# An interaction-network tower on one core: the route of layer 2's sums to the top layers, and the halving of tile 126

**Profiler page.** How to read it: one execution, slowest core, us unless ns; L and a number is a source line. 1 busy time by engine, 2 the same in 40 slices (tenths; PEclk the granted TensorE clock), 3 DMA queues, 4 the chain that set the end, 5 groups by cost and what they waited for, 6 DMA issues and landing times.

```text
span 863.3 us, 13937 instructions
## 1 busy us (share of the span) xinstructions
PE 854.4 (99%) x3583; PEld 672.2 (78%) x3583; DVE 778.2 (90%) x2392; ACT 680.4 (79%) x2231; POOL 655.3 (76%) x677
## 2 busy tenths in 40 slices
PE   8999999999999999999999999999999999999998
PEld 3777787777778777777877777787777778777866
DVE  4889999999999999999999999999999999999952
ACT  3778888888888888888888888888888888888832
POOL 5577788888887888778788877778878878866740
PEclk9999999999999999999999999999999999999988
DMA  5878866668677666777666687766668776664500
GB/s 168 200 201 197 199 133 139 158 161 185 163 170 151 135 157 162 182 165 181 146 131 153 162 182 167 178 151 131 150 158 185 168 178 137 139 145 93 99 6 0
DMA packets 54949, 130.86 MB, mean 152 GB/s; under 512 B 8020, under 2 KB 18996, under 8 KB 54869
## 3 DMA queue, kind: packets, MB, share of 16 engines
q0 software_dynamic: 22240, 68.17, 42.9%
q1 hardware_dynamic: 31090, 59.13, 22.4%
q10 hardware_dynamic: 1539, 2.67, 0.9%
HBM read 59.69 MB, written 4.20 MB: 74 GB/s over the span
## 4 chain that ended last, share of the span: by engine, by line
PE 96%; DMA 2%; DVE 1%; POOL 0%; ACT 0%; issue 0%; SPq 0%; ACTq 0%
PE t_act L784 13%; PE t_act L786 13%; PE t_act L785 13%; PE t_dve L784 13%; PE t_dve L786 13%; PE t_dve L785 13%; PE acc L751 7%; PE acc L756 5%; PE t_act L794 1%; PE acc L760 1%; DMA x_rows<-emb 1%; PE t_dve L805 1%; PE t_dve L841 1%; PE t_act L862 0%; PE t_dve L855 0%; DVE prod L577 0%
## 5 line engine op out<-in xcount | busy, mean ns | idle before, releaser
L420 ACT ACTIVATE prod<-t_act,weigh 128x128 f32<-128x128 f32 x2048 | 576.5, 373 | 101.5 <-PE t_act L786 96.6
L577 DVE SCALAR_TENSOR_TENSOR prod<-t_dve,weigh,prod 128x128 f32<-128x128 f32 x1792 | 481.5, 342 | 9.4 <-PE t_dve L786 7.4
L303 POOL TENSOR_TENSOR prod<-prod 128x512 f32<-128x512 f32 (+1 forms) x255 | 296.8, 1164 | 19.6 <-DMA prod<-prod 8.8
L784 PE MATMUL t_act<-w_hi,cur_hi 128*128 128x512 f32 x512 | 212.3, 415 | 0.0
L786 PE MATMUL t_act<-w_hi,cur_lo 128*128 128x512 f32 x512 | 199.7, 390 | 0.0
L785 PE MATMUL t_act<-w_lo,cur_hi 128*128 128x512 f32 x512 | 199.6, 390 | 0.0
L784 PE MATMUL t_dve<-w_hi,cur_hi 128*128 128x512 f32 x512 | 199.5, 390 | 0.0
L786 PE MATMUL t_dve<-w_hi,cur_lo 128*128 128x512 f32 x512 | 199.3, 389 | 0.0
L785 PE MATMUL t_dve<-w_lo,cur_hi 128*128 128x512 f32 x512 | 199.1, 389 | 0.0
L283 POOL DMA_DIRECT2D prod<-prod x126 | 118.9, 944 | 104.6 <-ACT prod L420 63.2
L264 POOL DMA_INDIRECT emb<-table_dram,all_ids x128 | 163.8, 1279 | 40.0 <-issue 30.0
(11 more groups left out here) (93 smaller groups left out, 572.9 us busy)
## 6 DMA issues: line engine op xcount, KB each, us to landing
prod<-prod POOLq DMA_DIRECT2D x126, 512.0 KB, 5.1
x_shift<-x_rows SPq DMA_DIRECT2D x62, 512.0 KB, 5.9
x_pair<-x_rows SPq DMA_DIRECT2D x94, 128.0 KB, 4.3
x_same<-x_rows SPq DMA_DIRECT2D x31, 256.0 KB, 3.3
x_rows<-emb SPq DMA_DIRECT2D x64, 64.0 KB
w_raw<-w_dram ACTq DMA_DIRECT2D x8, 256.0 KB, 4.1
emb<-table_dram,all_ids POOLq DMA_INDIRECT x128, 2.9
w_raw<-wt_dram SPq DMA_DIRECT2D x2, 512.0 KB, 9.9
```

The lines of the kernel that those rows point to most:

```text
L303: nc.gpsimd.tensor_tensor(src[:, dst, :], src[:, dst, :], src[:, other, :], ALU.add).then_inc(folded, 1)
L420: last = nc.scalar.activation(prod[i][:, HEADS * a + j, :], t_act[n % ARING][:, j * MAPS:(j + 1) * MAPS], ACT.Copy, scale=weigh[p][:, i, h ...
L577: nc.vector.scalar_tensor_tensor(dst, src, w, dst, ALU.mult, ALU.add).then_inc(added, 1)
L784: nc.tensor.matmul(bank[:, :], cur_hi[p][:, cols], w_hi[:, w], start=True, stop=False)
```

**Timings so far.**

- median of 3 runs: 865.25 us (864.55 to 865.81)
- profiled execution: 865.07 us, its span 863.3 us, mean granted clock 0.992
- busy, share of the span: PE 99%, DVE 90%, ACT 79%, POOL 76%
- chain of waits, by engine: PE 96%, DMA 2%, DVE 1%

**Computes.**

```python
e = stack([tbl_f[ids[:, f]] for f in range(32)], axis=1)         # 512 x 32 x 32
prev, outs = e, []
for W in (filter_0, filter_1):                                   # 128 maps each
    z = einsum('bhd,bmd->bhmd', e, prev)                         # h*m products per (b, d)
    prev = relu(einsum('bpd,pn->bnd', z.reshape(b, h * m, d), W[0]))
    outs.append(prev)
h = concatenate([concatenate(outs, axis=1).sum(-1), dense_ctx], axis=1)   # 512 x 272
h = maximum(h @ W_top1 + b_top1, 0)                              # 512
h = maximum(h @ W_top2 + b_top2, 0)                              # 256
y = h @ W_top3
```

**Patch.** The sums are first multiplied by a mask (`own`, 1 where the partition belongs to quarter q) into a copy with four columns per sum (`set_apart2`), so that one selection matrix serves all quarters: 4 products in place of 16. The sums of chunks 0 to 29 are copied in the last chunk after its first tile, and moved directly after layer 2's last product; those of chunks 30 and 31 follow at the end. The result stands in `acc1` in place of `t_act[0]`. The 8 unread products go away. The top layer's products with layer 1's sums wait for one bank each in place of all. `top_ctx(2)` and `top_ctx(3)` come later. Tile 126 is halved by a transfer like the other tiles.

```diff
+EARLY2 = CHUNKS - 2
...
-        pick = w_raw[:, spare:spare + QUARTERS * PICK].rearrange("x (q n) -> x q n", q=QUARTERS)
+        pick = w_raw[:, spare:spare + PICK]
+        own = w_raw[:, spare + PICK:spare + PICK + QUARTERS]
+        apart2 = x_shift[0].rearrange("x h (i c q) -> x h i c q", i=TILES, q=QUARTERS)
...
@@ GpSimd: fold, chunk
-            def fold(c, i, p, halve_here=False):
+            def fold(c, i, p):
...
-                if halve_here:
-                    pool.wait_ge(weighed, A_UPTO[tile + 1])
-                    pool.wait_ge(added, D_UPTO[tile + 1] * HEADS)
-                else:
-                    pool.wait_ge(halved[i % 2], (c * (TILES // 2) + i // 2 + 1) * 16)
-                steps = [(slice(0, half), slice(half, 2 * half))] * halve_here + FOLDS[half]
+                pool.wait_ge(halved[i % 2], (c * (TILES // 2) + i // 2 + 1) * 16)
+                steps = FOLDS[half]
...
-                    here = c == CHUNKS - 1 and i == TILES - 2
-                    if not here:
-                        halve(c, i)
+                    halve(c, i)
...
-                    if here:
-                        fold(c, i, p, halve_here=True)
...
+            fold(CHUNKS - 1, TILES - 2, (CHUNKS - 1) % 2)
@@ ScalarE
-            nc.scalar.activation(pool2_hi, t_act[0][:, :], ACT.Copy).then_inc(pool2_hi_ready, 1)
+            nc.scalar.activation(pool2_hi, acc1[:, :], ACT.Copy).then_inc(pool2_hi_ready, 1)
@@ VectorE
+            def set_apart2(chunks):
+                n = chunks.stop - chunks.start
+                dve.wait_ge(z_ready, (CHUNKS - 1) * 3)
+                dve.wait_ge(pool2_ready, chunks.stop)
+                dve.wait_ge(top_loaded, 16 * 8)
+                nc.vector.tensor_tensor(apart2[:, :, :, chunks, :].rearrange("x h i c q -> x (h i) c q"),
+                                        pool2[:, :, :, chunks].rearrange("x h i c -> x (h i) c")[:, :, :, None]
+                                        .to_broadcast([128, MAPS // DIM * TILES, n, QUARTERS]),
+                                        own[:, None, None, :].to_broadcast([128, MAPS // DIM * TILES, n, QUARTERS]),
+                                        ALU.mult).then_inc(apart2_ready, 1)
...
                 add_tile(c, 0, p)
...
+                if not more1:
+                    set_apart2(slice(0, EARLY2))
...
             sum2(CHUNKS - 1, (CHUNKS - 1) % 2)
+            set_apart2(slice(EARLY2, CHUNKS))
...
-            nc.vector.tensor_tensor(pool2_lo, t_act[0][:, :], pool2_hi.bitcast(fp32), ALU.subtract).then_inc(pool2_lo_ready, 1)
+            nc.vector.tensor_tensor(pool2_lo, acc1[:, :], pool2_hi.bitcast(fp32), ALU.subtract).then_inc(pool2_lo_ready, 1)
@@ TensorE
             def turn_sums(chunks):
-                to = t_act[0].rearrange("n (i c q) -> n i c q", i=TILES, q=QUARTERS)
-                for q in range(QUARTERS):
-                    for h in range(MAPS // DIM):
-                        left = PICK - 128 - h * DIM
-                        last = nc.tensor.matmul(to[:, :, chunks, q], pick[:, q, left:left + 128], pool2[:, h, :, chunks],
-                                                start=h == 0, stop=h == MAPS // DIM - 1)
+                to = acc1.rearrange("n (i c q) -> n i c q", i=TILES, q=QUARTERS)
+                for h in range(MAPS // DIM):
+                    left = PICK - 128 - h * DIM
+                    last = nc.tensor.matmul(to[:, :, chunks, :].rearrange("n i c q -> n i (c q)"), pick[:, left:left + 128],
+                                            apart2[:, h, :, chunks, :].rearrange("x i c q -> x i (c q)"),
+                                            start=h == 0, stop=h == MAPS // DIM - 1)
...
             over_chunks(chunk)
+            pe.wait_ge(cur1_ready, CHUNKS)
+            pe.wait_ge(apart2_ready, 1)
+            turn_sums(slice(0, EARLY2))
             pe.wait_ge(top_loaded, 16 * 8)
...
-                pe.wait_ge(added, D_UPTO[-1] * HEADS)
+                pe.wait_ge(added, (D_UPTO[-1] - DRING + f + 1) * HEADS)
...
-            for f in range(3):
-                top_ctx(f)
+            top_ctx(0)
+            top_ctx(1)
+            pe.wait_ge(apart2_ready, 2)
+            turn_sums(slice(EARLY2, CHUNKS)).then_inc(pool2_turned, 1)
+            top_ctx(2)
             pe.wait_ge(weighed, A_UPTO[-1])
-            pe.wait_ge(pool2_ready, CHUNKS - 1)
-            turn_sums(slice(0, CHUNKS - 1))
-            warm_up(HOLD_UPS, acc1)
-            pe.wait_ge(pool2_ready, CHUNKS)
-            turn_sums(slice(CHUNKS - 1, CHUNKS)).then_inc(pool2_turned, 1)
-            top_ctx(3)
...
                                  stop=True).then_inc(top1_done, 1)
-                if f == 0:
+                if f == 1:
+                    top_ctx(T1 - 1)
                     pool2_upper(T1 - 1)
```

More of the change, by code:

```diff
@@ L163, in dlrm_tower @@
         pool2_ready = sem("pool2_ready")
+        apart2_ready = sem("apart2_ready")
         pool2_turned = sem("pool2_turned")
@@ L241, in top_loads @@
                 sp.dma_start(ctx_sb[:, :], dense).then_inc(top_loaded, 16)
-                sp.dma_start(pick[:, :, :], identity).then_inc(top_loaded, 16)
+                sp.dma_start(w_raw[:, spare:spare + PICK + QUARTERS], identity).then_inc(top_loaded, 16)
                 sp.dma_start(wt1_raw, wt1[0:256, :].rearrange("(k p) n -> p k n", p=128)).then_inc(top_loaded, 16)
@@ L919 @@
     spread = spread.reshape(128, 1 + GROUPS, 128)
-    pick = np.zeros((128, QUARTERS, PICK), np.float32)
+    pick = np.zeros((128, PICK + QUARTERS), np.float32)
     for q in range(QUARTERS):
         for l in range(DIM):
-            pick[q * DIM + l, q, PICK - 128 + l] = 1.0
+            pick[q * DIM + l, [PICK - 128 + l, PICK + q]] = 1.0
     arrays = {
```

**Effect.** Faster: a run takes 1.1% less time than it did.

The kernel after takes 855.50 us (median of 4, 854.95 to 856.80) beside 865.53 for the kernel before in the same runs: a ratio of 0.9888, 95% interval 0.9865 to 0.9911. In a second comparison it took 855.84 us beside 864.54, ratio 0.9903 (0.9885 to 0.9922). The ratios are estimated over all executions and so differ a little from the quotient of the two medians. By the medians it is faster by 8.7 to 10.0 us. The profiled execution took 856.80 us, its span is 855.0 us, and the mean granted clock 0.996.

What follows compares the result with a forecast made beforehand. TensorE bounds the main loop, unchanged until its last chunk, and its queue holds up the tail: ScalarE starts some 9.9 us sooner, less 0.9 us for a later dense-feature product, net about 9 us, so 856.3 us, range 854.2 to 859.3.

Steps and rivals of the forecast that it cites:

- a wait of TensorE's: Tail, layer 2's last sums ready to ScalarE's read: 11.8 us before; ScalarE would start some 9.9 us sooner.
- the transfer for tile 126: Last chunk: the transfer lands about when VectorE's last fold runs, so neither gain nor loss was counted.
- TensorE's queue, not the sums: Tail before: sums ready at 834.1 us, read at 845.9; the 11.8 us between are TensorE's queued work.
- When ScalarE would read: Tail after: ScalarE starts on the moved sums at about 836.0 us, some 9.9 us sooner than 845.9.
- The move of the first 30 chunks: TensorE after layer 2's last product: 4 full-fp32 products of 480 columns, about 3.4 us, from 825.7 to 829.1.
- Which of the two chains would end last: Tail after: last sums ready at 834.6 us, TensorE free between 833.7 and 836; either could end last.
- The unread products: TensorE's tail before: listed among the work filling the 11.8 us between sums and read, without a size of their own.
- The later dense-feature product: Stream behind ScalarE's read: one dense-feature product comes later into it, costing 0.9 us at full clock.
- The 1920-column multiply: VectorE in the last chunk: an estimated 2.3 us, mostly taken up by its idle time.
- the forecast's other terms: Tail: ScalarE's start some 9.9 us sooner, less 0.9 us for a later dense-feature product; net about 9 us gained.
- The clock as the main doubt: TensorE's tail: granted clock uncertain, having been 0.53 after a 1.9 us idle gap and 0.50 in the top layer.
- the strongest way to slower: Tail: clock at half from 826 us to the end doubles moved queue and later dense layers, about 869 us; slower 0.02.

**Why the prediction was right.**

In short, the forecast was 856.3 us, from a wait of TensorE's that would shrink by 9.9 us and one product that would come later; 855.5 was measured. The main cause of the gain is this: in the kernel before, layer 2's last sums lay ready for 11.77 us until TensorE had moved them and ScalarE could read them; after the change it is 1.71 us, 10.1 us less, since little is left in TensorE's queue behind the sums. The mechanism is the one forecast. One term, the transfer for tile 126, was put at nothing and the times speak against that, so that the closeness of the total is in part luck.

- **That TensorE's queue, not the sums, set the end of the kernel before.** Right. In its chain of waits TensorE alone runs from 827.78 to 845.84 us: products with layer 1's sums (the split products) 4.57, dense features 2.77, the move of 31 chunks 5.39, unread products 1.86, the last move 3.47.
- **When ScalarE would read.** The forecast was 836.0 us on the scale of the kernel before. Measured were 836.54 in an execution whose main loop ended 0.76 later, so 835.8. The move of the first 30 chunks was put at 3.4 us and took 3.38, the last at 1.1 and took 1.24.
- **Which of the two chains would end last.** Left open in the forecast (TensorE free between 833.7 and 836). It is VectorE's, which makes the last sums: TensorE idled 0.73 us before the last move.
- **Where the gain comes from within the change.** The forecast did not part it. With the masks alone undone, 16 products for each move in place of 4, the kernel took 862.87 us, and the wait from the sums to ScalarE's read was 5.87 us: of the 10.1 us of that wait the masks bring 4.2 and the rest of the change 5.9. A part of the 4.2 is the clock: the last move's 16 products took 5.78 us at 0.62, and would take an estimated 3.6 at the 0.23 us each that the kernel before had at 0.99. By the time the masks bring more, 6.8 us between the two ratios, and the difference is not explained. With the masks kept and the early move put behind two dense-feature products, the kernel took 855.53 us: the place of the move is then worth nothing. The parts are not a sum. Either shortens one queue, and what goes below the sums' readiness is free. The waits for single banks and the places of the dense-feature products were not undone by themselves.
- **The unread products** were part of the queue: the kernel before without them took 863.54 us beside 866.11.
- **The later dense-feature product.** Put at 0.9 us; it stood in the chain for 1.39 us in the profiled execution, whose clock was at half or rising. From ScalarE's read to the end it is 18.46 us against 17.42, 1.0 more, and 17.06 in a second trace of the same kernel.
- **The 1920-column multiply** by the mask, for the first 30 chunks, was put at 2.3 us, taken up by VectorE's idle time. It took 2.15, and the sums were ready 8.59 us after layer 2's last product, as in the kernel before (8.63).
- **The transfer for tile 126**, taken as neither gain nor loss. On the chain that is right: GpSimd ends 0.15 us before VectorE's own last fold (832.54 and 832.69), and with the fold put back on GpSimd the time from layer 2's last product to ScalarE's read was the same (10.14 us). By the time it is not: with that fold put back alone the medians were 859.91 and 859.01 us, against 855.50 and 855.84. Six of its ten executions took 859.91 us or more, at a mean granted clock of 0.990 to 0.992; none of ten of the kernel after took more than 858.10, all at 0.996 to 0.998. Between the ratios lie 4.2 and 1.6 us, so the forecast's other terms, which were to make 9 us, made 5.5 to 6.8 without the transfer. It seems to work by way of the clock (0.53 and 0.62 behind the read in a traced execution of 860.12 us); how is not shown.
- **The clock as the main doubt.** Right as a doubt: it moved the tail behind the read between 15.56 and 20.13 us across the traces of the kernel after and its variants. The case named as the strongest way to slower, half clock from 826 us to the end and about 869 us, did not come: in the trace of the kernel after the clock was 1.00 until 835.26 and 0.50 from 836.5 to 842.15.

**What to carry to other kernels.**

Measure how long the data that the last stage needs lie ready before they are read, and list what the engine's queue holds in that time: everything that does not need those data belongs ahead of them, and what does need them is to be few instructions. For products of few columns the count is the price (here 0.23 us each for 4 as for 120 columns at full clock): spread one operand by a mask, off the chain, to make one wide product of several narrow ones. For wide ones it saves little: the 30 chunks' move took 3.38 us with masks and 3.73 without. Once the queue is shorter than the chain that makes the data, further reordering brings nothing: with the 30 chunks' move put later the kernel took 855.53 us beside 855.50. And a change that leaves the chain as it was can still show in the time, as the transfer for tile 126 did: look at all executions and their clocks, not at one trace.

**What the runs showed of the hardware.**

**The clock behind the last move differs between executions of the same program.** The kernel after ran at 0.50 from 836.5 to 842.15 in one trace; in its second trace, the stretch from 838.6 to 843.0 has 0.69. With the 30 chunks' move put late it was 1.00 from 837.5 to 842.0, with an idle time of 0.48 us before the last move in place of 0.73. The Trainium skill, "TensorE: Matmul & The Clock Gate", section "What's actually happening", says that the throttled level is the default and that activity releases it. The trace of the kernel after agrees in that the clock was at 0.50 behind the idle 0.73 us and the small products of the last move, and at 1.00 from 843.5, after TensorE had been busy without a gap from 835.26 on. But the same idle time does not always have the same effect: behind 1.92 us the split products ran at 0.53 in the kernel before, and behind 1.91 us at 1.00 in the kernel before without its unread products.

**So does the clock at the start.** From 22 to 26 us it was 1.00 in three of the eight traces, and in these the last product of layer 2 started at 825.48 to 826.24 us. In the other five it was 0.57 to 0.62, and that product started at 827.20 to 828.04. The two traces of the kernel after are one of each kind.

**Sixteen products of 4 columns took 3.63 us, sixteen of 120 columns 3.73.** These are full-fp32 products, each with its own weights, at a clock of 0.99 and 1.00: 0.23 us each, at thirty times the width. Four of 32 columns took 1.08 us at 1.00, 0.27 each, and four of 480 columns 3.38, 0.85 each. At a clock of 0.62 sixteen of 8 columns took 5.78 us, 0.36 each.

**VectorE's first fold took 1.24 or 2.35 us beside a fold of GpSimd.** In the kernel without masks both began within 0.01 us of each other; the chain shows VectorE's first fold, the one of 128x1024, at 2.35 us, where in the kernel after, with VectorE 0.10 us ahead, it took 1.24:

```profile
830.30 2.35 DVE prod L583
...
832.67 1.12 DVE prod L583
...
833.82 0.58 DVE prod L583
```

The Trainium skill, "SBUF — State Buffer", section "SBUF: two separate sides", says that the two engines share a pair of ports under an exclusive lock, and that the one that starts first holds it for its whole instruction. These rows fit that; no run here separated it from other causes. All three of VectorE's folds together took 4.08 us against 3.80, so the sums moved little.
